# Attention layers of a four-layer image network: tiles without energies interleaved with tiles that have them, and another place for a staged block

**Profile.** One profiled execution on the slowest core, in us unless ns is written; L12 is line 12 of the kernel. 1 busy time (PEld: TensorE's weight loads), 2 busy tenths in 40 slices (PEclk: granted clock), 3 DMA queues, 4 the chain that ended last, 5 costly groups with the idle time before them and its releaser, 6 DMA issues. The chain is left out here.

```text
span 2684.6 us, 34009 instructions
## 1 busy us (share of the span) xinstructions
PE 2548.5 (95%) x12584; PEld 1813.2 (68%) x12584; DVE 1451.5 (54%) x2307; ACT 1232.9 (46%) x2022; POOL 446.9 (17%) x415
## 2 busy tenths in 40 slices
PE   8999999999999999888999989989999998998998
PEld 7765556555665556434878768768787877776776
DVE  3355624563456624555356666665454655755743
ACT  3233443344334442345464654644655545555553
POOL 3110011100110010001011341341110213412401
PEclk9999999999999999987999999999999999999999
DMA  3000000000000000300402202204234041031141
GB/s 94 20 24 18 19 24 24 24 13 24 24 25 20 8 16 16 79 5 13 68 12 37 43 1 40 40 17 91 51 63 63 1 63 17 2 62 32 24 72 32
DMA packets 428930, 88.71 MB, mean 33 GB/s; under 512 B 343008, under 2 KB 428768, under 8 KB 428768
## 3 DMA queue, kind: packets, MB, share of 16 engines
q1 hardware_dynamic: 428768, 86.55, 16.2%
HBM read 27.78 MB, written 16.78 MB: 17 GB/s over the span
## 5 line engine op out<-in xcount | busy, mean ns | idle before, releaser
L1483 DVE TENSOR_TENSOR pg<-pexp,pg 128x1024 fp32r<-128x1024 f32 x256 | 318.2, 1243 | 501.3 <-ACT pg L1031 501.3
L1199 DVE TENSOR_REDUCE mpart<-psum 128x2 f32<-128x1024 f32 (+1 forms) x288 | 335.7, 1166 | 374.0 <-PE psum L626 297.2
L975 ACT ACTIVATE prob<-psum 128x1024 f32<-128x1024 f32 (+1 forms) x288 | 282.1, 982 | 438.4 <-PE psum L658 304.8
L519 PE MATMUL psum<-pg,t_planes 128*128 128x512 f32 x1024 | 412.4, 403 | 19.8 <-DVE stash L1294 18.3
L1031 ACT ACTIVATE pg<-pexp 128x1024 fp32r<-128x1024 f32 x256 | 271.7, 1061 | 331.3 <-PE psum L521 330.3
L520 PE MATMUL psum<-pg,t_planes 128*128 128x512 f32 x1024 | 406.6, 397 | 0.0
L521 PE MATMUL psum<-pg,t_planes 128*128 128x512 f32 x1024 | 406.5, 397 | 0.0
L519 PE MATMUL psum<-xn_planes 128*128 128x512 f32 x640 | 259.9, 406 | 18.0 <-DVE stash L1246 10.4
L519 PE MATMUL psum<-planes,w2h 128*128 128x512 f32 x576 | 261.8, 455 | 0.0
L520 PE MATMUL psum<-xn_planes 128*128 128x512 f32 x640 | 252.4, 394 | 0.0
L521 PE MATMUL psum<-xn_planes 128*128 128x512 f32 x640 | 252.4, 394 | 0.0
(11 more groups left out here) (231 smaller groups left out, 4127.1 us busy)
## 6 DMA issues: line engine op xcount, KB each, us to landing
kept<-kept SPq DMA_DIRECT2D x496, 64.0 KB, 2.3
kept<-stash SPq DMA_DIRECT2D x144, 64.0 KB, 2.3
xin<-in_x SPq DMA_DIRECT2D x32, 256.0 KB, 3.2
obuf<-in_x SPq DMA_DIRECT2D x32, 256.0 KB, 2.8
after_layer<-obuf SPq DMA_DIRECT2D x32, 256.0 KB, 2.2
xt_a<-after_layer SPq DMA_DIRECT2D x4, 1024.0 KB, 8.2
xt_b<-after_layer SPq DMA_DIRECT2D x4, 1024.0 KB, 10.5
out_x<-xt_a SPq DMA_DIRECT2D x16, 256.0 KB, 3.0
```

What stands on the lines that cost most here:

```text
L519: mm(o, wh, xh, start=start, stop=False)
L975: a(prob[:, e % 4, :, w0:], psum[:, exp_bank(g, i):exp_bank(g, i) + 2, w0:], ACT.Exp).then_inc(S["exp_done"], 1)
L1199: red(mpart[:, 2 * tp:2 * tp + 2, kc], psum[:, bank:bank + 2, 0:width], AX.X, ALU.max).then_inc(S["s_drained"], 1)
L1483: tt(Pl[:, n % 2], pexp[:, n % 2], Ph[:, n % 2].bitcast(F32), ALU.subtract).then_inc(S["pl_ready"], 1)
```

**Timings so far.**

| | before |
| --- | --- |
| median of 3 runs | 2689.47 us |
| profiled execution | 2686.33 us, span 2684.6 us |
| TensorE matmul busy | 2548.5 us (95%) |
| VectorE busy | 1451.5 us (54%) |
| ScalarE busy | 1232.9 us (46%) |
| GpSimd busy | 446.9 us (17%) |
| mean granted TensorE clock | 0.982 |
| transfers `kept<-kept` / `kept<-stash` | 496 / 144 of 64 KB |
| matmuls of the products (three lines) | 3 x 1024 |
| matmuls of the energies (three lines) | 3 x 640 |

**Reference program.**

```python
# x: (4, 64, 64, 128), float32
x = gated_resnet(x)                  # layer 0: convolutions, causal attention
x = pixel_attention(x, gamma1)       # layer 1, below
x = gated_pair(x)                    # layer 2, the "middle layer", below
x = pixel_attention(x, gamma3)       # layer 3

def pixel_attention(x, gamma):       # per image: q is 2048 positions x 256
    q = xs.reshape(B, C * R * R, hw)
    energy = jnp.einsum('bci,bcj->bij', q, q)        # symmetric
    d = jnp.sqrt(jnp.diagonal(energy, axis1=1, axis2=2))
    energy = energy / (d[:, :, None] * d[:, None, :])
    attn = jax.nn.softmax(energy, axis=-1)
    out = jnp.einsum('bcj,bij->bci', q, attn)
    return gamma * out + xs

def gated_pair(pair):
    left = pair @ W_left + b_left + pair @ W_eq + b_eq
    right_sum = jnp.sum(pair @ W_right + b_right, axis=2, keepdims=True)
    out = left * right_sum * jax.nn.sigmoid(pair @ W_gate + b_gate)
    return layer_norm(out @ W_out + b_out + pair)
```

**Patch.** In a layer's second half the row tiles go in the order of `SECOND`: two tiles without energies, then one with, four times, and the last four with energies. Tiles without energies take no pair of PSUM banks. The groups of the middle layer start at other tiles, as do the transposes, norms and scale factors at the end of a layer. The fifth turned block is staged in `stash` where it was the fourth; the fourth is staged in slot 3, the first goes to slot 4, the fifth to slot 3, and `evacuate` waits for the fifth transfer at a layer's first half. The waits that count tiles are rewritten through `behind`.

```diff
-BLOCKS = [(0, 2, 3, 1), (0, 1, 2, 3)]
+BLOCKS = [(0, 2, 3, 1)]
+SECOND = [0, 1, 8, 2, 3, 9, 4, 5, 10, 6, 7, 11, 12, 13, 14, 15]
 TURNED = [(0, 1), (2, 0), (2, 1), (3, 0), (3, 1)]
-TURNED_TO = [3, 0, 2, 1, 3]
+TURNED_TO = [4, 0, 2, 1, 3]
 def tile_of(n):
     ih, k = n // KT % 2, n % KT
-    return n // PER, ih, BLOCKS[ih][k // TILES] * TILES + k % TILES
+    return n // PER, ih, SECOND[k] if ih else BLOCKS[0][k // TILES] * TILES + k % TILES
+
+def behind(y, js):
+    return PER * y + KT + max(SECOND.index(j) for j in js) + 1
...
-L2_START = [6, 8, 10, 12, 14, 23, 25, 27]
-OUT_STEP = [10, 12, 14, 16, 18, 26, 28, 30, 31]
+L2_START = [6, 8, 10, 12, 14, 17, 20, 23]
+OUT_STEP = [8, 10, 12, 14, 16, 19, 22, 25, 27]
...
 # turns_first
-        items += [("qt", y + 1, (t - 23) // 3)] if t in (23, 26) else [("rd", y + 1, 0)] if t == 28 else []
+        items += [("qt", y + 1, 0)] if t == 23 else [("rd", y + 1, 0)] if t == 30 else []
+    if y < NL and t == 28:
+        items.append(("z", y, 0))
...
-        if t in OUT_STEP and not KT <= t < PER - 1:
+        if t in OUT_STEP:
             items.append(("oo", hosted(y), OUT_STEP.index(t)))
+        if t - 1 in L2_START:
+            items.append(("lg", hosted(y), L2_START.index(t - 1)))
 # turns_last
-    if y < NL and t == 24:
-        items.append(("z", y, 0))
-    if y < NL and hosted(y) is not None:
-        if t in OUT_STEP and KT <= t < PER - 1:
-            items.append(("oo", hosted(y), OUT_STEP.index(t)))
-        if t - 1 in L2_START:
-            items.append(("lg", hosted(y), L2_START.index(t - 1)))
-        if t in L2_START:
-            items.append(("pt", hosted(y), L2_START.index(t)))
-    if y + 1 < NL and t == 30:
-        items.append(("qt", y + 1, 2))
+    if y < NL and hosted(y) is not None and t in L2_START:
+        items.append(("pt", hosted(y), L2_START.index(t)))
+    if y + 1 < NL and t in (28, 30):
+        items.append(("qt", y + 1, t // 2 - 13))
 # pair_slots
-        order += ([("e", 0, n)] if n < NT else []) + turns_first(n) + turns_last(n)
+        order += ([("e", 0, n)] if n < NT and on_tensor(n) else []) + turns_first(n) + turns_last(n)
 # staging place
-            return stash if k == 3 or (y, k) == (0, 0) else slots[:, (4, 2, 1, None, 4)[k]]
+            return stash if k == 4 or (y, k) == (0, 0) else slots[:, (3, 2, 1, 3)[k]]
 # mirror: waits ahead of the transfers of block k
                 if k == 0 and y >= 1:
-                    sp.wait_ge(S["p_ready"], PER * (y - 1) + KT + 8)
+                    sp.wait_ge(S["e_mm"], energies_upto(PER * y - 1))
                 elif k == 1 and y >= 1:
-                    sp.wait_ge(S["p_ready"], PER * (y - 1) + KT + 4)
-                elif k in (2, 3):
+                    sp.wait_ge(S["p_ready"], behind(y - 1, range(4)))
+                elif k >= 2:
                     sp.wait_ge(mirror_sent[k - 1], TURNED_STEP * (y + 1))
-                elif k == 4:
-                    sp.wait_ge(S["p_ready"], PER * y + KT)
 # evacuate, on ScalarE and on VectorE
                 if h % 2 == 0:
-                    act.wait_ge(mirror_sent[3], TURNED_STEP * (h // 2 + 1))
+                    act.wait_ge(mirror_sent[4], TURNED_STEP * (h // 2 + 1))
...
 # VectorE, per tile t
-                if t == 23 and y < NL:
+                if t == 27 and y < NL:
                     scale_factors(y, 0)
-                if t == 26 and y < NL and LAYERS[y][0] == 1:
+                if t == 30 and y < NL and LAYERS[y][0] == 1:
                     sum_rows(y, 0)
```

More of the change, by code:

```diff
@@ L814, in energy @@
                 y, ih, j = tile_of(n)
+                if not on_tensor(n):
+                    return
                 pair = pair_free(("e", 0, n))
@@ L823, in energy @@
                     if (J, Q) in MIRRORED:
-                        pe.wait_ge(S["kept_done"], kept_upto(PER * y + KT + 11))
+                        pe.wait_ge(S["kept_done"], kept_upto(behind(y, range(8, 12)) - 1))
                         for t in range(TILES):
@@ L831, in energy @@
                                      XNH[:, r, i0:i0 + CHUNK], XNL[:, r, i0:i0 + CHUNK], r == 0, r == 1)
-                if on_tensor(n):
-                    last.then_inc(S["e_mm"], 1)
+                last.then_inc(S["e_mm"], 1)
             def apply(n):
@@ L981, in positions_high @@
                 if y >= 1:
-                    act.wait_ge(S["ap_mm"], PER * (y - 1) + KT + 2 * kk + 2)
+                    act.wait_ge(S["ap_mm"], behind(y - 1, (2 * kk, 2 * kk + 1)))
                 src = psum[:, bank, :].rearrange("p (k i) -> p k i", k=2)
@@ L997, in exponential @@
                 y, ih, j = tile_of(n)
-                pair = PAIR["e", 0, n]
-                act.wait_ge(S["e_mm"], energies_upto(n))
                 if n >= 2:
@@ L1013, in exponential @@
                     return
+                pair = PAIR["e", 0, n]
+                act.wait_ge(S["e_mm"], energies_upto(n))
                 if turned(n, 0) is not None:
@@ L1145, in _ @@
                     turn(item)
-                for kind, b, f in turns_last(n - 1):
+                for kind, b, f in turns_first(n):
                     if kind == "lg":
@@ L1228, in scale_factors @@
                 gz_ = gz[:, 8 * i:8 * i + 8]
-                dve.wait_ge(S["p_ready"], PER * y + KT + 8 * (i + 1))
+                dve.wait_ge(S["p_ready"], behind(y, range(8 * i, 8 * i + 8)))
                 tt(gz_, zsum[:, 0, 8 * i:8 * i + 8], zsum[:, 1, 8 * i:8 * i + 8], ALU.add).then_inc(S["gz_step"], 1)
@@ L1268, in turn_squares @@
                         dve.wait_ge(S["t_filled"], pairs_before(NG))
-                    elif y == 0 and k == 3:
+                    elif y == 0 and k == 4:
                         dve.wait_ge(mirror_sent[0], TURNED_STEP)
@@ L1273, in turn_squares @@
                             dve.wait_ge(y0_stored[i], 16 * (NG // 4))
[L1274 to L1277, removed]
+                    elif k in (0, 1):
+                        dve.wait_ge(S["p_ready"], behind(y - 1, range(4, 8)))
                     elif k == 2:
-                        dve.wait_ge(S["p_ready"], PER * (y - 1) + KT + 4)
+                        dve.wait_ge(S["p_ready"], behind(y - 1, range(4)))
                     elif k == 3:
+                        dve.wait_ge(mirror_sent[0], TURNED_STEP * (y + 1))
+                    else:
                         dve.wait_ge(S["x_pool"], 4 * y)
                         dve.wait_ge(S["x_dve"], 4 * y)
-                    else:
-                        dve.wait_ge(mirror_sent[0], TURNED_STEP * (y + 1))
                     nc.vector.transpose(staged(y, k)[:, j % TILES], pexp[:, n % 2, q * CHUNK:(q + 1) * CHUNK]).then_inc(S["turn_done"], 1)
@@ L1289, in evacuate @@
                 if h % 2 == 0:
-                    dve.wait_ge(mirror_sent[3], TURNED_STEP * (h // 2 + 1))
+                    dve.wait_ge(mirror_sent[4], TURNED_STEP * (h // 2 + 1))
                 if h >= 1:
@@ L1590, in keep_tiles @@
                         gp.wait_ge(S["p_ready"], n + 1)
-                        gp.wait_ge(mirror_sent[4], TURNED_STEP * (y + 1))
                         nc.gpsimd.tensor_copy(slots[:, KEPT_SLOT, j % TILES], pexp[:, n % 2, q * CHUNK:(q + 1) * CHUNK]).then_inc(S["kept_done"], 1)
```

**Predicted.** The prediction took TensorE as the bound in the attention layers, so only its idle time and what adds to it count. Its terms gave 2689.5 - 16 + 24 + 4 = 2701 us, taken as 2700, range 2672 to 2720 us.

**Outcome.** Slower: a run takes 4.6% more time than it did.

The changed kernel takes 2810.77 us (2809.94 to 2813.84, four runs) against 2687.93 us (the three runs of before given above and a fourth): a ratio of 1.0455, 95% interval 1.0443 to 1.0468, slower by 122.8 us. The forecast was 2700 us.

A forecast was written before the change was run, and what follows sets the result against it.

The forecast's parts named there:

- TensorE is the bound: In the attention layers matmuls follow each other 0.23 us apart outside a few waits; only TensorE's idle time and additions count.
- to shorten waits of the hosting layers: Hosting layers: spread groups shorten part of the waits, such as 2.6 us behind the scaling; within 4 us per layer.
- the order of tiles gains by covering the copy-out: Between halves: tile 18's energies, 2.8 us, cover the accumulators' copy; part of 4 us for each of four hosting layers, -16 us.
- the copy-out of the four first halves that host nothing waits for the last transfer: First halves hosting nothing: copy-out ends 9 us late, energies cover 2.8 us; +6 us in each of four layers, +24 us.
- no such wait: Hosting layers: the last transfer lands near 2221, ahead of the copy at 2227.5, so the copy-out does not wait.
- The term for the clock in these pauses: Layers hosting nothing: perhaps 4 us for a clock that falls during the pause for the last transfer.
- -16 + 24 + 4: Whole kernel: hosting layers -16 us, late copy-out +24 us, clock +4 us, added to 2689.5 us to give 2701 us.
- The forecast leaned to slower: Whole kernel: chance 0.58 of slower by over 0.3%, 0.17 of within 0.3%, 0.25 of faster by over 0.3%.
- The strongest way to the other side: Hosting layers lose most second-half waits, some 10 us each, and transfers land only 3 us late, covered: 2665 us; no separate chance.

**Why the prediction was wrong.**

The main cause of the slowdown: the steps of each of the 32 groups of the middle layer were drawn together, the output step from four tiles behind the start of the group (three in the second half) to two. Operands are split for TensorE into a high part, made by ScalarE, and what is left, the low part; that of the gated product is made by GpSimd. TensorE waited for this low part 32 times, 72.9 us in all. With the output steps four tiles behind again and all else of the change in place, the kernel took 2704.8 us instead of 2810.8. With the steps left where the change put them and one instruction moved on ScalarE, the high part of the gated product ahead of that of the exponentials, it took 2706.3 us. The closer steps alone in the kernel before cost 109.1 us.

- **That TensorE is the bound and only its idle time and what adds to it count: right.** The work stayed the same, and the 123.6 us of span are 86.5 us of idle time and 37.1 us of longer busy time.
- **The step that failed: the sum has no term for the steps of a group drawn together.** It counted on the groups spread over the layer to shorten waits of the hosting layers (those with groups of the middle layer in them), as part of 4 us in each, 16 us in all, and looked at where the groups start, not at how far the steps of one group stand from each other. The two new tables put an output two tiles behind its start, and left-and-gate ahead of the products of its tile. Of the chain between them (tanh, two operations on VectorE, high part, low part) the last two begin only when the products that release ScalarE are done; behind those lie one tile's energies of 2.8 us, and none in tiles without energies: 72.9 us of waits, and 106.0 us of time by the run with the outputs moved back. Left-and-gate, moved ahead of the products, waited another 33.1 us for the low part of its input; with it behind the products again, together with the outputs and the staging of before, 3.1 us were left. That ScalarE takes the high part of the gated product behind that of the exponentials could be read in the trace of before; there 8 us lay between the gate and this high part.
- **That the order of tiles gains by covering the copy-out (of the accumulators, at the end of a half): right in kind, too small.** With staging, outputs four tiles behind the start and left-and-gate behind the products put back, and only the order, the spread starts and the moved steps at the end of a layer kept, the kernel took 2643.8 us, 44.3 us under before, where 16 us were forecast. The waits for the copy-out (18.3 us), for the transposes of the kept block (11.4 us) and behind the scaling (10.4 us) all went; of other waits some 10 us came, so all waits fell from 67.5 to 37.3 us; and TensorE was busy 11.7 us less. How much of this the order gives by itself was not measured.
- **That the copy-out of the four first halves that host nothing waits for the last transfer, +6 us each: right.** TensorE waited 31.0 us there in four places, 7.75 us each where it had waited 1.56 us in the layer read: 6.2 us more. In the hosting layers no such wait appeared, as forecast. With the staging put back the kernel was 43.1 us faster; that is the whole wait of 31.0 us and 11.9 us of busy time.
- **The term for the clock in these pauses, 4 us: too small.** Busy time fell by 11.9 us with the staging put back. The same held for the waits that the forecast did not have: it fell by 33.9 us with the outputs moved back, or by 38.7 us with the one instruction moved.
- **The sum.** In place of -16 + 24 + 4: the output steps +106, the staging +43, the rest +18, the order with starts and end-of-layer steps -44. These add up to the 122.8 us by their making, as the 18 us are what is left when the first two are taken from the 167.0 us between the changed kernel and the one of 2643.8 us; they hold left-and-gate and its high part moved ahead, which were not put back by themselves, and what the parts do to each other.
- **The direction was luck.** The forecast leaned to slower because of the staging. As measured, the two effects that it had, -44 and +43 us, cancel; the kernel is slower by what the forecast left out.
- **The strongest way to the other side, 2665 us by losing waits of the hosting layers:** no such gain came in the change as made; the run of 2643.8 us shows it. The 2665 us do not follow from the 10 us given for each of four layers either, which make 2649.5 us; they stand for some 6 us in each.

The clock as the rows show it: after a wait of 3.25 us for the low part, at 2349.20 us, the matmuls of the changed kernel were first 0.23 us apart and from 2350.34 on some 0.42 us; after the wait of 7.39 us at the end of a first half they started 0.43 us apart. Windows of the changed kernel (length, busy time and count of TensorE, weight loads, VectorE, ScalarE, GpSimd, granted clock, transfer share, GB/s):

```profile
2330.00:2335.00 5.00, 3.62 (x16) 2.97 (x17) 3.10 (x14) 1.10 (x3) 3.88 (x5) 1.00 0.00 0
...
2345.00:2350.00 5.00, 1.75 (x11) 1.28 (x10) 3.19 (x11) 2.62 (x4) 1.85 (x2) 1.00 0.00 0
2350.00:2355.00 5.00, 5.00 (x19) 4.07 (x18) 1.02 (x4) 1.12 (x2) 3.70 (x4) 0.66 0.02 3
...
2125.00:2130.00 5.00, 4.52 (x11) 3.58 (x12) 1.56 (x2) 2.07 (x4) 0.66 (x1) 0.50 0.00 0
```

A granted clock of 0.50 is 1.2 GHz, of 1.00 it is 2.4 GHz; 0.66 is a stretch that had both. The Trainium skill, "TensorE: Matmul & The Clock Gate", section "What's actually happening", says that "the default state is throttled, and activity releases the throttle"; the windows agree in that 0.50 stands behind the 7.39 us and 0.66 behind the 3.25 us in which TensorE did nothing. But a wait does not always bring it: the equal wait of 3.25 us that ended at 2331.38 had 1.00 behind it. In the attention layers of the changed kernel, matmuls of 512 columns shown with over 0.6 us instead of 0.4 came within 4 us behind all four waits of 7 us and more, twelve of the sixteen of 3.2 us, eleven of the fourteen of 1.8 to 2.2 us and none of the 38 shorter ones.

**What to carry to other kernels.**

Before a step is moved nearer to the one that feeds it, follow the chain between them through every engine's program order: an instruction of the chain that stands behind one that waits for the bound engine starts only when that engine lets go, however short the chain's own work is. Here moving that one instruction ahead was worth 104.5 us, as much as two more tiles of distance. And judge a change that has several parts part by part: the order of tiles, with the spread starts and the moved end-of-layer steps, gained 44 us, and the closer steps and the staging that came with it cost nearly four times that (167.0 us).

**What the runs showed of the hardware that was not expected.**

- Short waits cost the bound engine more than their length. Removing 65.5 us of waits for the low part (72.9 to 7.4 us) by the one moved instruction also took 38.7 us from TensorE's busy time, for the most part as it ran at 1.2 GHz less: its mean granted clock went from 0.967 to 0.980, and of the attention layers' matmuls of 512 columns 35 instead of 195 were shown with over 0.6 us. At 0.20 us more from one start to the next (0.43 against 0.23) that makes some 32 us, an estimate.
- The low part on GpSimd took a median of 1787 ns in the changed kernel and of 1286 ns with the one instruction moved, over 32 groups each, for the same 128x512 operands. In the two groups read above, what differs is when it began against VectorE's subtraction of two operands from SBUF, first in the changed kernel, then with the instruction moved:

```profile
2242.22 1.23 DVE L1484 TENSOR_TENSOR pg<-pexp,pg 128x1024 fp32r<-128x1024 f32 x1 [2.46 <-ACT pg L1034]
...
2221.13 1.23 DVE L1484 TENSOR_TENSOR pg<-pexp,pg 128x1024 fp32r<-128x1024 f32 x1 [2.46 <-ACT pg L1034]
```

  In the changed kernel the low part began at 2242.79, 0.57 us after VectorE; with the instruction moved it began at 2219.41, 1.7 us ahead of VectorE, and was done before. The Trainium skill, "SBUF — State Buffer", section "SBUF: two separate sides", calls the port pair that both engines share an exclusive lock, held for the whole instruction by whichever began first, also for a VectorE instruction with two inputs in SBUF against a GpSimd one that reads SBUF. By that rule GpSimd would have stood still until 2243.4 and then needed its 1.3 us, to 2244.7; the trace has its end at 2244.58 and agrees within 0.2 us.
